# The first attention's convolution and softplus: GpSimd's share moved to ScalarE and VectorE

## The diff under test

GpSimd no longer takes part in the convolution or in the polynomial. ScalarE, when it copies a turned group out of PSUM, also writes the last tap plus the bias into `shift` straight from PSUM; VectorE adds the other three taps of both chunks. The degree-10 polynomial for log1p(u)/u becomes degree 9, factored as a line times four quadratics, each (u + shift)^2 + rest: ScalarE computes the line and the four squares, VectorE multiplies them together, for both halves. The order of norms, convolutions and copies on ScalarE and VectorE is changed too. No part of the reference is left out.

```diff
# constants
+K_ROOT = K_BIAS + 2          # four shifts and the line's offset
-    fit = ...Chebyshev.fit(u, np.log1p(u) / u, 10, domain=[0, 1])
-    return [float(x) for x in fit.convert(kind=...).coef]
+    fit = ...Chebyshev.fit(u, np.log1p(u) / u, 9, domain=[0, 1])
...
+    return shifts, rests, (float(coef[-1]), float(-coef[-1] * line))
...
+        SQUARE = [lent[2][0], lent[2][1]] + [q[...].bitcast(F32) for q in (xhB, xlB)]
+        LINE = xhC[:, :, :].rearrange("p c n -> p (c n)").bitcast(F32)
# GpSimd
-            for n in range(2):
-                ...
-                    ins = nc.gpsimd.tensor_tensor(o, o, TAPPED[n][k], ALU.add)
-            for n in range(2, NG):
-                ...
-                nc.gpsimd.tensor_scalar(o, taps[-1], weight(TAPS - 1), SM[:, S_CB + 1:S_CB + 2], ALU.mult, ALU.add)
-                for k in range(TAPS - 1):
-                    ins = nc.gpsimd.tensor_scalar(TAPPED[0][k], taps[k], weight(k), 1.0, ALU.mult, ALU.mult)
-                for k in range(TAPS - 1):
-                    ins = nc.gpsimd.tensor_tensor(o, o, TAPPED[0][k], ALU.add)
             gate_rows(range(4))
-            pool.wait_ge(e_u_ready, 2)
-            u, p = Ut[:, HALF:L], PP[:, HALF:L]
-            g(nc.gpsimd.tensor_scalar(p, u, coef[-1], 1.0, ALU.mult, ALU.mult)).settle()
-            for k in coef[-2:0:-1]:
-                g(nc.gpsimd.tensor_scalar(p, p, k, 1.0, ALU.add, ALU.mult)).settle()
-                g(nc.gpsimd.tensor_tensor(p, p, u, ALU.mult), poly_ready if k == coef[1] else None)
             gate_rows(range(4, NT // 2))
# ScalarE
-                for c in reversed(range(C)):
+                for c in range(C):
+                    a(nc.scalar.activation(shift[:, c, b, hs], PS[2 * (n % 2) + c][:, :], ACT.Identity,
+                                           scale=SM[:, tap:tap + 1], bias=SM[:, S_CB + c:S_CB + c + 1]), last_tap)
                     a(nc.scalar.copy(xnT[...], PS[2 * (n % 2) + c][:, :]), a_xnT)
-            def taps(n):
-                ...
-            turned_rows(0)
-            taps(0)
-            turned_rows(1)
-            taps(1)
-            turned_rows(2)
-            turned_rows(3)
-            conv_silu(0)
-            conv_silu(1)
-            for n in range(NG):
-                hidden_high(n)
+            for n in range(NG):
+                turned_rows(n)
+            hidden_high(0)
+            hidden_high(1)
+            conv_silu(0)
+            conv_silu(1)
+            hidden_high(2)
+            hidden_high(3)
+            def squares(h):
+                if h:
+                    act.wait_ge(squares_used, h)
+                nc.scalar.activation(LINE, Ut[:, cs], ACT.Identity, scale=slope, bias=K[:, K_ROOT + 4:K_ROOT + 5])
+                for i, s in enumerate(SQUARE):
+                    a(nc.scalar.activation(s, Ut[:, cs], ACT.Square, bias=K[:, K_ROOT + i:K_ROOT + i + 1]), squares_ready)
                     exp_u(0)
+                    squares(0)
                     signs()
...
                     exp_u(1)
+                    squares(1)
# VectorE
-            for n in range(NG):
-                ... statistics of all four groups, then all norms
+            first_stats(0)
+            first_stats(1)
+            first_norm(0)
+            first_stats(2)
+            first_norm(1)
+            first_stats(3)
+            first_norm(2)
+            first_norm(3)
 def conv(n, c):
-                for i in reversed(range(TAPS)):
+                dve.wait_ge(last_tap, C * n + c + 1)
+                for i in reversed(range(TAPS - 1)):
...
-            conv(0, 0)
-            conv(1, 0)
-            conv(2, 0)
-            for n in range(NG):
-                hidden_low(n)
-            conv(3, 0)
+            for n in range(2):
+                for c in range(C):
+                    conv(n, c)
+            hidden_low(0)
+            hidden_low(1)
+            for c in range(C):
+                conv(2, c)
+            hidden_low(2)
+            hidden_low(3)
+            for c in range(C):
+                conv(3, c)
 def softplus(h):
-                if h == 0:
-                    v(V.tensor_scalar(p, u, coef[-1], None, ALU.mult)).settle()
-                    for k in coef[-2:0:-1]:
-                        v(V.scalar_tensor_tensor(p, p, k, u, ALU.add, ALU.mult)).settle()
-                else:
-                    dve.wait_ge(poly_ready, 1)
-                v(V.scalar_tensor_tensor(up, p, coef[0], u, ALU.add, ALU.mult)).settle()
+                before = LINE
+                for i, rest in enumerate(log1p_over_u()[1]):
+                    dve.wait_ge(squares_ready, len(SQUARE) * h + i + 1)
+                    v(V.scalar_tensor_tensor(p, SQUARE[i], rest, before, ALU.add, ALU.mult), ...).settle()
+                    before = p
+                v(V.tensor_tensor(up, p, u, ALU.mult)).settle()
```

More of the change, by code:

```diff
@@ L55 @@
 K_BIAS = K_ENO + E
-K_END = K_BIAS + 2
+K_ROOT = K_BIAS + 2
+K_END = K_ROOT + 5
 S_CW, S_CB, S_MB, S_RW, S_SG, S_SU, S_DEC = 0, 8, 10, 12, 14, 20, 26
@@ L84, in constants @@
     k[:, K_BIAS + 1] = 0.5 * np.log(SS_UP)
+    shifts, _, (_, offset) = log1p_over_u()
+    k[:, K_ROOT:K_ROOT + 4] = shifts
+    k[:, K_ROOT + 4] = offset
     return k
@@ L91, in log1p_over_u @@
     u = 0.5 + 0.5 * np.cos((np.arange(n) + 0.5) * np.pi / n)
-    fit = np.polynomial.chebyshev.Chebyshev.fit(u, np.log1p(u) / u, 10, domain=[0, 1])
-    return [float(x) for x in fit.convert(kind=np.polynomial.Polynomial).coef]
+    fit = np.polynomial.chebyshev.Chebyshev.fit(u, np.log1p(u) / u, 9, domain=[0, 1])
+    coef = fit.convert(kind=np.polynomial.Polynomial).coef
+    roots = np.roots(coef[::-1])
+    pairs = sorted((z for z in roots if z.imag > 1e-9), key=lambda z: z.real)
+    (line,) = [z.real for z in roots if abs(z.imag) < 1e-9]
+    shifts = [float(-z.real) for z in pairs]
+    rests = [float(z.imag ** 2) for z in pairs]
+    assert len(pairs) == 4
+    return shifts, rests, (float(coef[-1]), float(-coef[-1] * line))
 class Track:
@@ L220, in build @@
                 for q in (XNB, XNC, XNR)]
-        TAPPED = [[lent[i][n] for i in range(TAPS - 1)] for n in range(2)]
+        SQUARE = [lent[2][0], lent[2][1]] + [q[:, :, :].rearrange("p c n -> p (c n)").bitcast(F32) for q in (xhB, xlB)]
+        LINE = xhC[:, :, :].rearrange("p c n -> p (c n)").bitcast(F32)
         GATES = [CHs[:, 0], CHs[:, 1], lent[0][0], lent[0][1]]
@@ L303, in build @@
         a_stats, a_rstd, a_xn, a_xn_ps, a_xnT = sem("a_stats"), sem("a_rstd"), sem("a_xn"), sem("a_xn_ps"), sem("a_xnT")
-        last_tap, tapped, conv_c1, hidl_ready, poly_ready, gate_w, gate_w16 = (
-            sem("last_tap"), sem("tapped"), sem("conv_c1"), sem("hidl_ready"), sem("poly_ready"), sem("gate_w"), sem("gate_w16"))
+        last_tap, hidl_ready, squares_ready, squares_used, gate_w, gate_w16 = (
+            sem("last_tap"), sem("hidl_ready"), sem("squares_ready"), sem("squares_used"), sem("gate_w"), sem("gate_w16"))
         conv_ready, shift_ready = sem("conv_ready"), sem("shift_ready")
@@ L449, in _ @@
             g(nc.gpsimd.tensor_tensor(b1L[:, :], b1_s[:, :], b1H[:, :], ALU.subtract), gate_w16)
-            for n in range(2):
-                h, b = divmod(n, B)
-                o = shift[:, 1, b, h * HALF:(h + 1) * HALF]
-                for k in range(TAPS - 1):
-                    pool.wait_ge(tapped, (TAPS - 1) * n + k + 1)
-                    ins = nc.gpsimd.tensor_tensor(o, o, TAPPED[n][k], ALU.add)
[L457 to L461, removed]
-            for n in range(2, NG):
[L463 to L467, removed]
-                nc.gpsimd.tensor_scalar(o, taps[-1], weight(TAPS - 1), SM[:, S_CB + 1:S_CB + 2], ALU.mult, ALU.add)
-                for k in range(TAPS - 1):
-                    ins = nc.gpsimd.tensor_scalar(TAPPED[0][k], taps[k], weight(k), 1.0, ALU.mult, ALU.mult)
-                g(ins).settle()
-                for k in range(TAPS - 1):
-                    ins = nc.gpsimd.tensor_tensor(o, o, TAPPED[0][k], ALU.add)
-                    if k < TAPS - 2:
-                        g(ins).settle()
-                g(ins, conv_c1)
             def gate_rows(ms):
@@ L487, in _ @@
             gate_rows(range(4))
-            pool.wait_ge(e_u_ready, 2)
-            coef = log1p_over_u()
-            u, p = Ut[:, HALF:L], PP[:, HALF:L]
-            g(nc.gpsimd.tensor_scalar(p, u, coef[-1], 1.0, ALU.mult, ALU.mult)).settle()
-            for k in coef[-2:0:-1]:
-                g(nc.gpsimd.tensor_scalar(p, p, k, 1.0, ALU.add, ALU.mult)).settle()
-                g(nc.gpsimd.tensor_tensor(p, p, u, ALU.mult), poly_ready if k == coef[1] else None)
-                if k != coef[1]:
-                    g.settle()
             gate_rows(range(4, NT // 2))
@@ L621, in turned_rows @@
                 act.wait_ge(a_xn_ps, n + 1)
-                for c in reversed(range(C)):
-                    a(nc.scalar.copy(xnT[:, c, b, TAPS - 1 + h * HALF:TAPS - 1 + (h + 1) * HALF], PS[2 * (n % 2) + c][:, :]), a_xnT)
```

(62 more changed lines are left out.)

## The computation

```python
x = layernorm(hidden_states)                      # 2 x 1024 x 256
y = sum(pad(x)[:, i:i + L] * conv_w[:, i] for i in range(4)) + conv_b
shift = silu(y)
r, k = split(shift @ in_proj_w.T)                 # 64 each
u = sigmoid(x @ w0.T @ w1.T + b1) * x
mg = shift @ mem_gate_w.T + mem_gate_b
sel, tau = softplus(mg[..., :64]), sigmoid(mg[..., 64:])
it_gate, g = sel ** tau, -sel * tau
k = k / max(norm(k), 1e-12) * it_gate
# per step: S = exp(g) * S + k u^T;  o = r S / 8
out = o + shift * residual_weight
```

## Where the time went without the edit

| what | value |
|---|---|
| time, median of 3 runs (lowest to highest) | 625.32 us (624.12 to 626.4) |
| the profiled execution's span | 623.7 us |
| busy share: TensorE, VectorE, ScalarE, GpSimd | 78%, 61%, 39%, 46% |
| convolution on VectorE, first to last instruction | 22.04 to 46.09 us, 2.47 of it low halves of the hidden |
| levels of the first half on VectorE | 60.71 to 88.73 us |
| output loop of the first half | about 101 to 117 us |

### One profiled run, no edit

One profiled execution on the slowest core, in us unless ns is written; L12 is line 12 of the kernel. 1 busy time (PEld: TensorE's weight loads), 2 busy tenths in 40 slices (PEclk: granted clock), 3 DMA queues, 4 the chain that ended last, 5 costly groups with the idle time before them and its releaser, 6 DMA issues.

```text
span 623.7 us, 10281 instructions
## 1 busy us (share of the span) xinstructions
PE 484.7 (78%) x3927; PEld 328.9 (53%) x3927; DVE 382.2 (61%) x820; ACT 244.0 (39%) x461; POOL 288.8 (46%) x202
## 2 busy tenths in 40 slices
PE   0785628755997969979684630899999999999992
PEld 0431324442644435544452530687878878787882
DVE  5999796896266797987799770334262433426230
ACT  2784401210055636456152230535252443525330
POOL 4880680414032424233245466055739475473922
PEclk9978656955599999979788555799999999999997
DMA  8000000033430000000070322817356281733222
GB/s 254 1 2 1 3 0 1 17 135 119 171 111 2 0 0 2 1 2 0 1 253 17 108 72 94 263 56 166 109 111 166 54 218 62 158 116 62 27 27 32
DMA packets 37381, 46.68 MB, mean 75 GB/s; under 512 B 3041, under 2 KB 33378, under 8 KB 37346
## 3 DMA queue, kind: packets, MB, share of 16 engines
q1 hardware_dynamic: 30050, 36.70, 18.6%
q0 software_dynamic: 7296, 9.51, 8.3%
HBM read 28.61 MB, written 17.58 MB: 74 GB/s over the span
## 4 chain that ended last, share of the span: by engine, by line
PE 54%; DVE 32%; issue 4%; ACT 3%; POOL 3%; DMA 2%; SPq 0%; DVEq 0%; POOLq 0%
PE psum L907 49%; DVE arena L1332 3%; POOL xdisp L547 3%; DVE arena L1531 2%; PE psum L1075 2%; PE psum L1246 1%; DVE arena L1421 1%; DVE arena L361 1%; DVE arena L1419 1%; DVE arena L1526 1%; DMA X<-in_x 1%; DVE arena L1422 1%; PE psum L935 1%; DVE arena L1360 1%; DVE XNB L361 1%
## 5 line engine op out<-in xcount | busy, mean ns | idle before, releaser
L907 PE MATMUL psum<-arena 128*128 128x256 f16 (+6 forms) x2680 | 264.9, 275 | 32.7 <-DVE arena L1420 17.0
L907 PEld LDWEIGHTS psum<-arena 128*128 128x128 f16 (+5 forms) x2680 | 196.5, 113 | 86.0 <-DVE arena L1420 18.1
L1738 DVE SCALAR_TENSOR_TENSOR arena<-psum,arena 128x320 f16<-128x320 f32 x128 | 62.9, 492 | 141.7 <-ACT arena L885 141.4
L573 POOL TENSOR_TENSOR arena<-arena 128x2048 f16<-128x2048 f32 x14 | 63.0, 4518 | 78.9 <-DVE arena L1749 78.9
L582 POOL DMA_INDIRECT out<-arena x40 | 62.3, 1558 | 23.3 <-ACT arena L894 13.7
L885 ACT ACTIVATE arena<-psum 128x320 f16<-128x320 f32 x128 | 56.0, 437 | 41.9 <-PE psum L907 38.4
L516 POOL TENSOR_TENSOR arena<-arena 128x512 f16<-128x512 f32 (+1 forms) x24 | 27.9, 1171 | 66.9 <-ACT arena L771 66.9
L894 ACT ACTIVATE arena<-psum,arena 128x256 f32<-128x256 f32 x40 | 19.0, 475 | 84.3 <-PE psum L907 84.3
L547 POOL DMA_INDIRECT xdisp<-arena x32 | 36.0, 1126 | 24.9 <-DVE arena L1640 16.0
L907 PE MATMUL psum<-downQ,arena 128*128 128x256 f16 x192 | 27.5, 291 | 8.2 <-DVE X L1560 6.3
L1246 PE MATMUL psum<-ident_s,arena 128*128 128x128 f16 x160 | 16.2, 230 | 22.7 <-DMA arena<-xdisp 22.4
(11 more groups left out here) (217 smaller groups left out, 881.4 us busy)
## 6 DMA issues: line engine op xcount, KB each, us to landing
arena<-in_w SPq DMA_DIRECT2D x16, 1024.0 KB, 5.2
xdisp<-ZR SPq DMA_DIRECT2D x40, 130.0 KB, 2.1
arena<-xdisp SPq DMA_DIRECT2D x7, 650.0 KB, 5.6
X<-in_x SPq DMA_DIRECT2D x4, 512.0 KB, 7.4
out<-X SPq DMA_DIRECT2D x4, 512.0 KB, 6.1
WST<-in_downT SPq DMA_DIRECT2D x1, 768.0 KB, 4.8
WST<-in_wqkv SPq DMA_DIRECT2D x1, 768.0 KB, 5.7
WST<-in_gateT SPq DMA_DIRECT2D x1, 704.0 KB, 5.4
```

Of the source, the lines that this page charges most:

```text
L573: g(nc.gpsimd.tensor_tensor(lo[:, par], stage, hi[:, par], ALU.subtract), done)
L907: return nc.tensor.matmul(o, l, r, start=start, stop=stop)
L1738: v(V.scalar_tensor_tensor(FL[:, f, us], PS[2 + 2 * (f % 2) + u][:, 0:CW], 0.0, FH[:, f, us], ALU.max, ALU.subtract), fl_ready)
```

## Timing with the edit

Faster: a run takes 2.5% less time than it did.

| | before | after |
|---|---|---|
| time, median (lowest to highest), 4 runs each | 625.22 us (624.12 to 626.4) | 609.5 us (606.34 to 610.35) |
| ratio, 95% interval | | 0.9746 (0.9727 to 0.9765) |
| the profiled execution's span | 623.7 us | 607.3 us |
| busy: TensorE, VectorE, ScalarE, GpSimd | 78%, 61%, 39%, 46% | 80%, 60%, 41%, 40% |

The account below looks back on a forecast made before the run. VectorE was taken as the limit where the change acts, slowed by GpSimd. Gains of 4.5 (front), 10.8 (levels) and 1.0 (products) less 0.3 (output loop) made 16.0 us: 625.3 to 609.3 us, range 605.0 to 614.5.

Parts of the forecast that it names:

- VectorE at 0.72 us a convolution step with GpSimd silent: Convolution: 24 VectorE steps at 0.72 us, 17.3 us instead of 21.6 without the low halves, 4.3 less.
- 4.5 us ahead of the levels, with ScalarE then last: Convolution and first softplus: about 4.5 us gained, ScalarE ending last, its logarithm near 50.5 instead of 55.17.
- 10.8 us in four levels, 1 us in the products: First half: four levels from 4.30 to 1.60 us each, 10.8 us; the two products behind them about 1 more.
- The level term: First half's levels without GpSimd's polynomial beside them: four times 2.70 us, 10.8 us gained.
- 0.3 us given back in the output loop: Second softplus grows by four operations, 2.9 us, inside the output loop where TensorE is the limit; perhaps 0.3 us shows.
- The sum: Whole kernel: 4.5 + 10.8 + 1.0 - 0.3 = 16.0 us gained, from 625.3 to 609.3 us.
- The first term: Stretch of convolution and first softplus, ahead of the levels: about 4.5 us gained.
- the second: Four levels of the first half: 10.8 us gained.

## Looking back

### Why the prediction was right in its total, and which step failed

The main cause of the 15.7 us (625.2 to 609.5 us) is that GpSimd's elementwise work slowed VectorE on the critical path, and the change took that work away. With the removed polynomial put back on GpSimd into a tile that nobody reads, and all else as after, the kernel took 618.0 us: 8.5 us of the 15.7 are lost again, with the levels at 4.30 us each once more. With idle adds put beside the convolution instead, its steps went from 0.75 to 1.44 us and the kernel took 620.95 us in one run, on a chip on which the kernel before took 624.51.

Point by point:

- **VectorE at 0.72 us a convolution step with GpSimd silent.** Held, at 0.75 us for each of the 24 steps. The convolution itself went from 21.6 to 17.9 us without the low halves, 3.7 us less where 4.3 had been forecast. It ended 6.1 us earlier, because its first instruction also began 2.4 us earlier, at 19.62 us instead of 22.04, and the sum had no term for that. About 2.0 us of it are the norms: the last two had run beside GpSimd's first adds and had taken 1.36 and 1.43 us, where an undisturbed one takes 0.41. The other 0.4 us came from the input: a wait of 0.7 us for its second part fell away, while its first part landed 0.4 us later in this execution.
- **4.5 us ahead of the levels, with ScalarE then last.** The size was near (5.75 us at level 3), the engine was wrong: this is the step that failed. ScalarE was indeed the last before the logarithm, which came at 48.35 us and not at 50.5. One part of that lies in the projection ahead of it. Its first 16 matmuls took 6.14 us before, at a granted clock of 0.55 behind 4.84 us of idle TensorE; in the kernel after TensorE idled only 1.64 us there, the clock was 1.00 and they took 3.70 us. But level 3 doesn't follow from the logarithm. It waits for an unbroken run of 21.5 us on TensorE that begins with the keys' square, and ScalarE's five new passes stand ahead of that square and hold it at 42.2 us, where it was before. TensorE idles 4.0 us for it and then goes on at a granted clock of 0.53. With the keys moved ahead of the squares, nothing else changed, the square sums started 2.3 us sooner and level 3 came at 64.75 us instead of 66.75, although VectorE's level 0 came 0.7 us later. How much that is worth is known only roughly. The kernel's median of 608.07 us is 1.4 us lower, but the two intervals overlap, and with the order unchanged level 3 came at 65.51 us in the run with GpSimd's idle polynomial, where the clock fell only 1.2 us into the matmuls.
- **10.8 us in four levels, 1 us in the products.** The mechanism is shown; the sizes were 9.5 and 1.36 us. The level term counted four levels at 4.30 us before, but the first of them had taken only 3.36 us: GpSimd's polynomial had begun at 71.98 us, 0.5 us ahead of it, and the level's first operation took 0.43 us where in the next level it took 1.37. After the change one level waits 0.47 us for TensorE. That VectorE keeps the pace held otherwise: TensorE, put at about 1.5 us a level, was busy for 0.6 to 1.2 us in each.
- **0.3 us given back in the output loop.** The size was near: the four extra operations cost VectorE 2.9 us there, TensorE is the limit, and the lead shrank from 16.58 to 16.2 us. But half of that was gone before the first of them ran (16.40 us at the second addition to X, with TensorE's products slower there), so they cost 0.2 us at most.
- **The sum** of 4.5 + 10.8 + 1.0 - 0.3 = 16.0 us was measured as 5.75 + 9.5 + 1.36 - 0.36 = 16.2 us in the traces and 15.7 in the medians. The first term was 1.25 us too small and the second 1.3 us too large; that the total came out within 0.3 us of the measured one is luck.

Told apart by parts: the new norms and convolution alone took 619.0 us (6.4 us gained, all ahead of level 3), the new polynomial alone 611.8 us (13.6 us gained, 10.85 in the stretch from level 3 to the copies and 3.2 ahead of it). Their sum is 20.0 us. The 4 us that are missing in the full change are in the front stretch, where a shorter convolution and a shorter softplus chain relieve the same engine, VectorE; once either is done, others end last. In the full change the new polynomial brings nothing in front: the convolution alone has level 3 at 66.04 us, both together at 66.75. Its worth is GpSimd's absence from the levels.

On the contention itself, the runs show this: a VectorE operation with two tensors in SBUF slows beside GpSimd's elementwise work (0.75 to 1.44 us), and one with a tensor in PSUM and one in SBUF does not (0.68 us in both). One SBUF input alone is no protection: the norms have only one, and took 0.41 us undisturbed and 1.36 and 1.43 us beside GpSimd's adds. The Trainium skill, "SBUF — State Buffer", section "Who interferes with whom", says that a VectorE instruction with two SBUF inputs contends with a GpSimd instruction that reads SBUF, and that one with at most one SBUF input does not, unless it runs in a two-port mode, which it says forms like the norm's `tensor_scalar` can enter. By that rule the trace agrees in all three cases. That section of the Trainium skill calls the shared ports an exclusive lock, and the two engines do take turns at 1.41 and 1.46 us. But a GpSimd add of that run took 1.04 us where VectorE was not ahead of it and a step alone takes 0.69, together 1.73 us, so their recorded times overlap in part; what happens inside an operation no run here shows.

The granted clock fell to 0.55 behind 4.84 us of idle TensorE and to 0.53 behind 4.02 us, and stood at 1.00 behind 1.64 us. It does not fall at the same moment each time: behind the same 4.02 us, in the run with the idle polynomial, it stood at 1.00 for the first 1.2 us of matmuls before it fell to 0.52. The Trainium skill, "TensorE: Matmul & The Clock Gate", section "What's actually happening", has TensorE at 1.2 GHz after a time of idleness and at 2.4 GHz after it has been busy for a time; the trace agrees, with 16 projection matmuls at 6.14 and at 3.70 us.

### What to carry to other kernels

Before giving GpSimd elementwise work "for free", look at the VectorE operations that run beside it and compare their duration with the same form elsewhere in the trace: if they take longer there and are on the path, GpSimd's work is paid for by VectorE. Here a polynomial of 19 GpSimd operations, 17 of them inside the stretch, cost about 9.8 us; operations with two SBUF inputs slowed, and so did the one-input norms. When work is moved to another engine, ask what it stands ahead of in that engine's queue, not only whether the engine has room: five passes of ScalarE held up the keys that TensorE was waiting for. And two fixes that relieve the same engine in one stretch don't add up.

### What the runs showed of the hardware that was not expected

Beside GpSimd's add of one tile to itself VectorE's step took 1.46 us, start to start, and beside its adds of two different tiles 1.67 us. GpSimd's own adds start 1.41 us apart with one tile (1.37 us each) and 1.67 us apart with two in the kernel before (1.60 us each), so VectorE's pace goes by the length of GpSimd's operation. The price is not a fixed factor on VectorE but depends on the partner.

GpSimd pays as well, but less: its one-tile add took 1.04 us with VectorE not ahead of it and 1.37 us in turn with VectorE, while the step went from 0.69 to 1.41 us.
